# Self-attention outputs in a perceiver layer: which operand is stationary, and where the softmax sums are applied

### Which function is being tuned?

```python
Q = rope((x @ qw).reshape(batch, seq, n_heads, n_dim))   # batch 2, seq 128, 16 heads of 32
K = rope((x @ kw).reshape(batch, seq, n_heads, n_dim))
V = (x @ vw).reshape(batch, seq, n_heads, n_dim)
score = einsum('bhqd,bhkd->bhqk', Q, K) / sqrt(n_dim) - 1e10 * (1 - causal)
weights = softmax(score - max(score))
merged = einsum('bhqk,bhkd->bhqd', weights, V).reshape(batch, seq, 512)
x = x + merged @ ow
```

### What was edited?

In `weigh_values` the operands swap: the values (32 columns a head) become the stationary operand and the transposed weights move, so that the output comes out transposed, each head on 32 partitions of the bank. The transposes of the outputs go. Since a row sum now belongs to a column, the inverse sums are repeated 32 times a head by GpSimd (`repeat_inverses`), transposed by TensorE (`turn_inverses`), copied out of the bank by ScalarE (`inverse_rows`), and VectorE multiplies the outputs by them in their own bank (`norm_outputs`); ScalarE and VectorE then split that bank into `AT` (`weighed_hi`, `transposed_lo`). The core of the diff:

```diff
@@ GpSimd
             gp.memset(KV[:, 0:1024].bitcast(U32), 0).then_inc(s_kz, 1)
+            def repeat_inverses(b):
+                pool.wait_ge(s_inv, b + 1)
+                gp.tensor_copy(an[:, b, :].rearrange("p (h e) -> p h e", h=SH),
+                               small[:, 32 + 16 * b:48 + 16 * b].unsqueeze(2).broadcast_to([P, SH, SD])).then_inc(s_rep, 1)
+
+            repeat_inverses(0)
             pool.wait_ge(s_sc, 8)
...
             last.then_inc(s_iota, 1)
+            repeat_inverses(1)
@@ ScalarE
+            def inverse_rows(b):
+                act.wait_ge(s_row, b + 2)
+                ac.activation(IROW[:, b, :], RBANK[b], ACT.Copy).then_inc(s_rowc, 1)
+
+            def weighed_hi(b):
+                act.wait_ge(s_ao, b + 1)
+                ac.activation(AT[:, HI, :, L * b:L * b + L], OUT2[b].rearrange("p (c t) -> p c t", c=4), ACT.Copy).then_inc(s_th, 1)
+                nb[0] += 1
...
-            for g in range(2, 8):
+            for g in range(2, 6):
                 exps(g)
-            transposed_hi(AT, 0)
-            transposed_hi(AT, 1)
+            inverse_rows(0)
+            exps(6)
+            exps(7)
+            weighed_hi(0)
+            inverse_rows(1)
+            weighed_hi(1)
@@ VectorE
+            def invert(b):
+                dve.wait_ge(s_se, 4 * b + 4)
+                ve.reciprocal(small[:, 32 + 16 * b:48 + 16 * b], small[:, 16 * b:16 * b + 16]).then_inc(s_inv, 1)
+
             def norm_outputs(b):
-                dve.wait_ge(s_se, 4 * b + 4)
-                inv = small[:, 32 + 16 * b:48 + 16 * b]
-                link(ve.reciprocal(inv, small[:, 16 * b:16 * b + 16]))
+                dve.wait_ge(s_rowc, b + 2)
                 dve.wait_ge(s_pv2, 4 * b + 4)
-                ve.tensor_tensor(AO[:, b, :].rearrange("p (h e) -> p h e", h=SH), OUT2[b].rearrange("p (h e) -> p h e", h=SH),
-                                 inv.unsqueeze(2).broadcast_to([P, SH, SD]), ALU.mult).then_inc(s_ao, 1)
+                ve.tensor_tensor(OUT2[b][:, :], OUT2[b][:, :], IROW[:, b, :], ALU.mult).then_inc(s_ao, 1)
...
             probs_copy(3)
+            invert(0)
             row_max(6)
             row_max(7)
             norm_outputs(0)
             probs_copy(4)
             probs_copy(5)
             transposed_lo(AT, 0)
+            invert(1)
             probs_copy(6)
@@ TensorE
                 for h in range(4):
                     cs = slice(SD * (4 * c + h), SD * (4 * c + h) + SD)
-                    last = te.matmul(OUT2[b][:, cs], PV2[:, g % 4, P * h:P * h + P], VV[:, b, cs], start=True, stop=True)
+                    last = te.matmul(OUT2[b][ROWS4[h], P * c:P * c + P], VV[:, b, cs], PV2[:, g % 4, P * h:P * h + P], start=True, stop=True)
                 last.then_inc(s_pv2, 1)
+
+            def turn_inverses(b):
+                pe.wait_ge(s_rep, 4 + b + 1)
+                if b == 1:
+                    pe.wait_ge(s_sm, 8)
+                for c in range(4):
+                    last = te.transpose(RBANK[b][:, P * c:P * c + P], an[:, b, P * c:P * c + P], ident[:, :])
+                last.then_inc(s_row, 1)
...
             turn_weights(4)
-            turn_rows(AO, 0, s_ao, 1)
+            turn_inverses(0)
             turn_weights(5)
+            pe.wait_ge(s_rowc, 2)
             weigh_values(4)
             weigh_values(5)
             turn_weights(6)
             turn_weights(7)
+            turn_inverses(1)
             weigh_values(6)
             weigh_values(7)
             mix_rows(0)
-            turn_rows(AO, 1, s_ao, 2)
```

More of the change, by code:

```diff
@@ L232, in perceiver_layer @@
         s_ex = sem("s_ex"); s_exe = sem("s_exe"); s_exb = sem("s_exb"); s_fin = sem("s_fin"); s_an = sem("s_an")
-        s_ao = sem("s_ao")
+        s_ao = sem("s_ao"); s_inv = sem("s_inv"); s_row, s_rowc, s_rep = c_norm0, c_norm1, c_x0
         w4 = lambda w: w.rearrange("(k p) n -> p k n", p=P)
@@ L295, in perceiver_layer @@
         hnA = raw[:, 0:1024].rearrange("p (b n) -> p b n", b=B)
-        AO = QR
+        IROW = QR
+        RBANK = (pV[:, :], pS[:, 0, :])
         ROWS4 = [slice(SD * h, SD * h + SD) for h in range(4)]
@@ L575, in _ @@
             load_slot(12)
-            sp.wait_ge(s_tt, 10)
+            sp.wait_ge(s_tt, 8)
             sp.dma_start(hn[:, 0, :], bd.partition_broadcast(P)).then_inc(d_bd, 16)
@@ L966, in transposed_hi @@
             def transposed_hi(dst, b):
-                act.wait_ge(s_tt, nb[0] + 1)
+                act.wait_ge(s_tt, nb[0] + 1 - 2 * (nb[0] >= 8))
                 ac.activation(dst[:, HI, :, L * b:L * b + L], TBANK[nb[0]].rearrange("p (c t) -> p c t", c=4), ACT.Copy).then_inc(s_th, 1)
@@ L1867, in turn_rows @@
                 last.then_inc(s_tt, 1)
-                nb[0] += 1
+                nb[0] += 3 if nb[0] == 5 else 1
             def last_rows(k0, k1, joined):
```

### What does the profiler show before the change?

The page is one execution under the profiler, slowest core; times in us unless marked ns, Lnnn a source line. Parts: engine busy times, 40 slices in busy tenths (PEclk is TensorE's granted clock), DMA queues, the critical chain, the costliest instruction groups (busy, mean ns, idle before and its releaser), DMA issues.

```text
span 901.6 us, 17320 instructions
## 1 busy us (share of the span) xinstructions
PE 855.2 (95%) x6297; PEld 800.6 (89%) x6297; DVE 581.5 (64%) x1540; ACT 437.5 (49%) x1017; POOL 349.0 (39%) x362
## 2 busy tenths in 40 slices
PE   3999999999999999999999999999998789998997
PEld 2899999999999999999999999999878689996885
DVE  7455557566577877665565666777766347755885
ACT  4575554554556564545446464445416024334652
POOL 5723634534464656446454523333002010003442
PEclk9999999999999999999999999999996779999999
DMA  5446336465466677675655656877577255932310
GB/s 189 167 155 199 134 107 233 177 241 218 177 233 239 218 256 259 215 254 189 245 183 211 233 189 229 329 272 259 192 282 336 77 214 218 375 135 95 113 48 24
DMA packets 71110, 183.04 MB, mean 203 GB/s; under 512 B 6337, under 2 KB 19569, under 8 KB 65009
## 3 DMA queue, kind: packets, MB, share of 16 engines
q1 hardware_dynamic: 70928, 181.90, 56.5%
q10 hardware_dynamic: 96, 0.02, 0.0%
HBM read 130.00 MB, written 50.86 MB: 201 GB/s over the span
## 4 chain that ended last, share of the span: by engine, by line
PE 81%; DVE 8%; issue 4%; ACT 3%; DMA 2%; POOL 1%; SPq 0%; DVEq 0%; ACTq 0%; POOLq 0%
PE pJ L1621 14%; PE pJ L1623 14%; PE pJ L1622 14%; PE pV L1751 7%; PE pS L1729 4%; PE pT L1737 3%; PE pS L1737 3%; PE pT L1729 2%; PE pS L1621 2%; PE pS L1623 2%; PE pS L1622 2%; PE pX L1652 1%; DVE late L1578 1%; PE pV L1621 1%; DMA WS<-w_split 1%
## 5 line engine op out<-in xcount | busy, mean ns | idle before, releaser
L1621 PE MATMUL pJ<-WV,XT 128*128 128x256 f32 x544 | 158.6, 292 | 0.1
L1622 PE MATMUL pJ<-WV,XT 128*128 128x256 f32 x544 | 153.8, 283 | 0.0
L1623 PE MATMUL pJ<-WV,XT 128*128 128x256 f32 x544 | 153.7, 283 | 0.0
L848 ACT ACTIVATE SP<-SP,xneg 128x768 f32<-128x768 f32 (+1 forms) x96 | 85.8, 895 | 120.1 <-DVE xneg L1200 120.1
L1621 PE MATMUL pJ<-XT,WK 128*128 128x384 f32 (+1 forms) x384 | 126.9, 331 | 3.8 <-DVE VT L1096 2.8
L1623 PE MATMUL pJ<-XT,WK 128*128 128x384 f32 (+1 forms) x384 | 125.2, 326 | 0.0
L1622 PE MATMUL pJ<-XT,WK 128*128 128x384 f32 (+1 forms) x384 | 125.1, 326 | 0.0
L1096 DVE TENSOR_TENSOR KT<-pJ,KT 128x384 fp32r<-128x384 f32 x96 | 51.0, 534 | 88.9 <-ACT KT L825 88.5
L1621 PEld LDWEIGHTS pJ<-WV,XT 128*128 128x128 f32 x544 | 104.1, 191 | 0.8 <-DVE KT L1096 0.3
L1622 PEld LDWEIGHTS pJ<-WV,XT 128*128 128x128 f32 x544 | 104.2, 192 | 0.0
L1623 PEld LDWEIGHTS pJ<-WV,XT 128*128 128x128 f32 x544 | 104.0, 191 | 0.0
(11 more groups left out here) (364 smaller groups left out, 2189.3 us busy)
## 6 DMA issues: line engine op xcount, KB each, us to landing
WS<-w_split SPq DMA_DIRECT2D x14, 2048.0 KB, 8.7
WV<-wv_split SPq DMA_DIRECT2D x20, 1024.0 KB, 7.5
WK<-wk_split SPq DMA_DIRECT2D x40, 512.0 KB, 4.4
w_split<-wkst SPq DMA_DIRECT2D x40, 512.0 KB, 3.3
w_split<-wvst SPq DMA_DIRECT2D x40, 512.0 KB, 4.0
XA<-w_split SPq DMA_DIRECT2D x4, 2048.0 KB, 12.7
xraw<-in_ctx SPq DMA_DIRECT2D x7, 768.0 KB, 5.5
wk_split<-WK SPq DMA_DIRECT2D x8, 512.0 KB, 4.0
```

The costliest lines, as they stand in the source:

```text
L848: ac.activation(SP[:, I % 2, h, 0:w], SP[:, I % 2, h, 0:w], ACT.Exp, bias=xneg[:, I % 2, h:h + 1], scale=XSC, accum_out=total).then_inc(c_ ...
L1621: te.matmul(dst, a(HI), b(HI), start=start, stop=False)
L1622: te.matmul(dst, a(HI), b(LO), start=False, stop=False)
L1623: return te.matmul(dst, a(LO), b(HI), start=False, stop=stop)
```

### How long did it take before?

| what | us |
|---|---|
| median of 3 runs | 902.45 |
| profiled execution, its own time | 903.4 |
| its span | 901.6 |
| TensorE matmul busy | 855.2 (95%) |
| VectorE busy | 581.5 (64%) |
| ScalarE busy | 437.5 (49%) |
| GpSimd busy | 349.0 (39%) |
| share of PE in the chain that ended last | 81% |
| mean granted clock of TensorE | 0.977 |

### What was predicted before the run?

TensorE was taken to bound the stretch from 685.1 to 710.2 us until another engine ends last. Products save 5.6 us, the inverse chain takes some back: 902.45 less about 4 gives 898.5 us, range 894.0 to 903.5.

### Did it help?

The kernel now needs 0.69% less time.

The changed kernel takes 895.61 us (median of 20 runs, 892.16 to 898.49), the kernel before 901.53 us beside it (20 runs, 896.33 to 907.27). The ratio is 0.9931, 95% interval 0.9913 to 0.9948, so about 6 us less.

A forecast was written before the change was run, and what follows sets the result against it.

The forecast's parts named there:

- TensorE is what ends last here: From 685.1 to 710.2 us TensorE alone is the chain of waits; time it sheds before the first projection is real.
- a group costs five slots, 1.07 us: Value products of four heads: column quarters overlap, one head's two records stay in order; 5.6 us less over eight groups.
- the full overlap that the prediction named as a rival: Value products: all eight records of a group overlap, the exponentials bind, 6 us go, 896.4 us; no separate chance given.
- the granted clock of the stretch is 0.5 and may be taken as given: From 685.1 to 710.2 us TensorE's granted clock is 0.5, the 1.2 GHz level, taken from the profile before.
- load and stream merely change places, 1.7 us a group without overlap: Value products: load goes 128 to 32 columns wide, stream 32 to 128; eight records end to end win nothing over 1.77 us.
- without overlap the change would end slower, at 903.8 us: Value products: column quarters do not overlap, so batch 1's inverse chain only adds about 1.3 us; no separate chance given.
- the inverse chain and the exponentials then end last: Before the first projection: TensorE's savings count until ScalarE, VectorE or the inverse chain ends last; projection at 701.5, not 705.4.
- the 2.3 us before the second projection stay: Residual add, statistics and low part before the second projection keep their 2.3 us, and all behind stays too.

### Why was the prediction right on the time, and where its reasons failed?

The forecast was 898.5 us, range 894.0 to 903.5; the kernel took 895.61 us against 901.53.

**The main cause of the gain is that the value products became shorter.** At the same granted clock, 0.5, a pair of groups took 1.01 us instead of 3.55. On the chain of waits the products fell from 13.90 to 2.67 us, and the stretch from the last score product to the first projection from 20.25 to 13.36 us, where ScalarE's exponentials and the chain of the inverse sums now end last. A second cause, the granted clock coming back early, overlaps with it, as told below.

**That TensorE is what ends last here, so that time off it is real: right.** Before the change the chain of waits runs through TensorE alone from 685.1 us to the end of the first projection. With one value product of four left in the kernel before, and nothing else changed, it took 896.65 us against 901.44, the stretch 13.0 us, with the clock at 0.5 for all of it.

**That a group costs five slots, 1.07 us, as two records of a head stay in order: this term was mis-sized.** Sixteen records, two groups, measured 1.01 us at clock 0.5, 0.5 us a group. This is close to the full overlap that the prediction named as a rival, with the exponentials binding and 896.4 us; that rival came true, and the middle of the forecast was 2.9 us too slow. The overlap of column quarters is real: with all heads of a group in one quarter the same records took 2.71 us. The Trainium skill, "TensorEngine Tiling (Array Packing)", section "Key Properties", says that tiles can load and multiply in parallel; these two numbers agree. But the overlap adds little to the time: without it the kernel took 897.33 us, with it 895.61, and the intervals of the two ratios overlap.

**That the granted clock of the stretch is 0.5 and may be taken as given: this step failed.** The sum priced every record at the 1.2 GHz level on both sides. In the traces the low clock lasts 27.3 us before the change and 10.2 us after, up to the end of the first projection. Alone, a returning clock is worth 5 us: with each value product of the kernel before streaming 128 value columns instead of 32, four times the multiplications, old operand order and old scaling, it took 896.51 us against 901.78 (ratio 0.9949, interval 0.9931 to 0.9967), with the low clock cut to 3.4 us, pairs of groups at 1.9 to 2.05 us instead of 3.55, and the first projection in 2.81 us instead of 4.81. The kernel before, unchanged, had a mean clock of 0.982 or more in 16 of 63 executions, with a median of 897.3 us where the others took 902.64; in which stretch the clock was higher is not on record.

In the changed kernel the same clock is worth less, since TensorE has little left on the chain while it is high. Two pieces there are shorter by it: the first projection, 3.76 us instead of 4.81, and the transposes of the inverse sums of batch 0, 0.45 us where those of batch 1 took 0.96 at 0.5. That is about 1.6 of the 7.9 us between the two traces (an estimate from these rows). It fits that without the inverse chain the stretch took 11.3 us with the clock at 0.5 for 10.2 of them. Shorter products alone and a returning clock alone bring about 5 us each, and both together 6: against its own executions with the higher clock, the kernel before lies only 1.7 us above the changed one.

What brought the clock back in the changed kernel stays open. The swap also makes the moving operand 128 columns long, but with streams of 32 columns the changed kernel had its clock back after the same 6.8 us, and without the inverse chain, with streams of 128, only after 10.2. The Trainium skill, "TensorE: Matmul & The Clock Gate", section "What's actually happening", says that the throttled state is the default and that activity releases it. The changed kernel agrees, its clock rose after 6.8 us in which TensorE was busy for 6.7; the kernel before does not by the busy time that the profile shows, 27.1 of 27.4 us with the clock at 0.5 throughout.

**That load and stream merely change places, 1.7 us a group without overlap: somewhat too high.** With the narrow load and all heads in one quarter a group took 1.36 us at clock 0.5, half of the 2.71 of a pair. With a load of 128 columns as well it took 1.80, against 1.77 before.

**That without overlap the change would end slower, at 903.8 us: wrong.** The kernel with all heads of a group in one quarter took 897.33 us against 901.44, and with the wide load on top 896.66 against 901.61. The step that failed is again the fixed clock: later pairs took 1.46 to 1.74 us in the one and 1.79 to 2.05 in the other.

**That the inverse chain and the exponentials then end last: right, with sizes off.** The GpSimd repeat took 0.61 us where 1.1 was estimated, the transposes behind it 0.96 where 0.85 was. With the inverse chain left out the stretch took 11.3 us instead of 13.4. This is why a faster clock and shorter products do not add up: with TensorE's part shorter by either, other engines end last, ScalarE, VectorE and GpSimd for 5.8 us of the stretch here, VectorE for 4 us of it in the kernel before with the long stream.

**That the 2.3 us before the second projection stay: right.** They are 2.27 us both before (710.19 to 712.46) and after (701.29 to 703.56).

So the range held for a reason that the prediction had in the main, shorter products until another chain binds, and with some luck: it priced neither the size of the overlap nor the clock rightly, and had there been no overlap its own sum, 903.8 us, would have been over 6 us off.

What stays open: each kernel was profiled once, and the places where the clock falls and rises differ between executions. How much of the gain an execution owes to the clock is therefore known for the traced ones alone.

### What carries over to other kernels?

Read the granted clock of a stretch before pricing it, and ask what the change does to the clock as well as to the count of records. A TensorE that the profile shows busy without a pause may run at half clock: in the kernel before, streaming 128 columns instead of 32 in the same place brought the clock back and took 5 us off, although TensorE multiplied more. Then ask whether TensorE is on the chain of waits while the clock is high; where it is not, the clock pays little. A saving on one engine is worth only what the next chain leaves of it: two savings of 5 us each gave 6 together. And look at the clock of every execution of the kernel before: if it comes in two forms, its median and its one trace stand for the commoner form alone.

### What did the runs show of the hardware?

- At clock 0.5, sixteen f32 product records took 3.55 us with a 128-column load and a 32-column stream, 3.60 with 128 and 128 (the last 0.3 us at 1.0), 2.71 with 32 and 128 in one column quarter, and 1.01 with 32 and 128 across four quarters.
- Across four quarters, thirty-two records took 1.86 us at clock 0.5 and 1.01 at 1.0.
- The clock stayed at 0.5 for 27.3 us of the kernel before while TensorE showed no idle time from 682.3 to 710.2 us. With a 128-column stream in the same place it was back after 3.4 us.
- The kernel before, unchanged, had a mean clock of 0.974 to 0.979 in 47 of 63 executions (median 902.64 us) and of 0.982 to 0.986 in 16 (median 897.3 us).
- In the changed kernel the clock rose after 6.8 us at 0.5, with streams of 128 columns, with every product done twice, and with streams of 32 columns alike. It fell again at 695.7 us, behind a gap of 1.4 us; with ten extra transposes in the two gaps it fell at 702.3 us instead, and the first projection took 2.99 us instead of 3.76.
